# A five-layer decoder kernel: a causal mask moved to VectorE, set-up memsets moved to GpSimd, slot places and ranks changed, two banks for the last exponentials

### What does this kernel compute?

```python
# layer 2, causal attention (layer 0 has the same mask)
scores = jnp.einsum('bhqd,bhkd->bhqk', q, k) * HD ** (-0.5)
causal = jnp.tril(jnp.ones((T, T), bool))
scores = jnp.where(causal[None, None], scores, -jnp.inf)
attn = jax.nn.softmax(scores, axis=-1)
...
# layer 4: probabilities, weighted by a side input, then the router
gates = jax.nn.softmax(tokens @ wg)
expert_idx = jnp.argmax(gates, axis=-1)
```

### What does the change do?

Five things change. The causal mask of units 19 to 23 (layer 2) is added by VectorE to the bank after the scores, instead of by TensorE ahead of them. The ranks within a slot change: in layer 4 VectorE's weighting now follows the other steps of its slot. The table of places changes in every layer. The exponentials of the last unit alternate between their own buffer and the banks of the maxima. Memsets and token copies of the first block move from VectorE to GpSimd, most of them behind the barrier.

```diff
+MASK_ADDED = range(2 * 8 + 3, 3 * 8)
-ENDS, MASK, EXP, TRIM, MAX, WEIGHT, OTHER, MIX = range(8)
+ENDS, MASK, EXP, TRIM, MAX, WEIGHT, OTHER, MIX = 0, 1, 2, 4, 3, 6, 5, 7
...
-        {"H": -20, "T": -17, "q": -16, "q end": -15, "k": -14, "k end": -14, "sums": -13, "spread": -10, "split": -8,
-         "stack": -6, "v": -4, "v end": -4, "shift": 8, "y0": 21, "y1": 21, "yT": 24, "w": 26, "w end": 26,
-         "scaled": 27, "Tf": 28, "gate": 28, "e0": 29, "e2a": 30, "route": 30, "down0": 30, "e3a": 31, "e2b": 31,
-         "e3b": 32, "e2c": 33, "down3": 34, "e1a": 34, "e1b": 35, "down2": 35, "down1": 36, "normf": 38},
+        {"H": -20, "T": -17, "q": -16, "q end": -15, "k": -14, "k end": -14, "sums": -13, "spread": -10, "split": -7,
+         "stack": -5, "v": -4, "v end": -4, "shift": 8, "y0": 20, "y1": 21, "yT": 23, "w": 24, "w end": 26,
+         "scaled": 26, "Tf": 28, "gate": 29, "e0": 29, "e2a": 30, "route": 30, "down0": 31, "e3a": 31, "e2b": 31,
+         "e3b": 32, "e2c": 33, "down3": 34, "e1a": 35, "e1b": 35, "down2": 35, "down1": 36, "normf": 39},
...
-                put(at(p), MASK, "max mask", u, p)
+                if u not in MASK_ADDED:
+                    put(at(p), MASK, "max mask", u, p)
...
-            for k in range(2):
-                dve.memset(QKS[k][:, :, :, :].bitcast(F32), 1.0)
-            dve.memset(ones_b[:, :], 1.0)
-            dve.memset(CLEAR[:, 0:TOKEN], 0.0)
-            dve.memset(CLEAR[:, TOKEN:WIDE], 1.0)
-            dve.wait_ge(tokens_in, 16)
-            for b in range(B):
-                dve.tensor_copy(XR[b][:, :, TOKEN].bitcast(I32), tokens[:, b, :])
-                dve.memset(XR[b][:, :, TOKEN + 1:WIDE], 0.0)
+            dve.memset(QKS[0][:, :, :, :].bitcast(F32), 1.0)
...
+    EXPBANK = [ESLOT[0][:, :, :, :], MSLOT[0][:, :, :].rearrange("p a (k q) -> p a k q", k=TT)]
+    def exp_bank(u, p):
+        return p % 2 if u == UNITS - 1 else 0
...
         def slot_for_exp(u, p):
-            n = PAIRS * u + p
-            if n >= ESLOTS:
-                pe.wait_ge(*exped.at(*divmod(n - ESLOTS, PAIRS)))
+            at = exp_bank(u, p)
+            if at == 1 and p == 1:
+                for a in range(2):
+                    pe.wait_ge(*maxima_read(u, PAIRS - 1, a))
+            if at in last_in_exp:
+                pe.wait_ge(*exped.at(*last_in_exp[at]))
+            last_in_exp[at] = u, p
+            return EXPBANK[at]
...
+            clear = l not in MASKED or u in MASK_ADDED
...
+                if u in MASK_ADDED:
+                    diagonal = ps.rearrange("p (n k) -> p n k", k=P)[:, 0:2 * TT:2, :]
+                    then(dve.tensor_tensor(diagonal, diagonal, causal_q[:, :].unsqueeze(1).to_broadcast([P, TT, P]), ALU.add))
...
-        pool.memset(QKS[2][:, :, :, :].bitcast(F32), 1.0).then_inc(*stack_ones(2))
+        for k in range(1, RING):
+            pool.memset(QKS[k][:, :, :, :].bitcast(F32), 1.0).then_inc(*stack_ones(k))
+        pool.memset(ones_b[:, :], 1.0)
...
```

More of the change, by code:

```diff
@@ L123, in schedule @@
     PLACE = (
[L124 to L127, removed]
[7 rows of a table removed]
[L135 to L139, removed]
+        {"T": -12, "q": -10, "q end": -9, "k": -9, "k end": -8, "stack": -7, "v": -3, "v end": -3, "shift": 8,
+         "y0": 20, "y1": 21, "yT": 24, "w": 26, "w end": 26, "norm": 37},
+        {"context": -21, "context sums": -14, "centre": -14, "H": -14, "T": -12, "TC": -11, "q": -10, "mask": -10,
+         "q end": -10, "k": -8, "k end": -8, "mask row": -8, "xb": -6, "stack": -6, "v": -4, "v end": -4, "shift": 8,
[7 rows of a table added]
+         "norm": 29},
+        {"keys": -16, "masks": -15, "T": -13, "q": -10, "q end": -10, "k": -9, "k end": -8, "stack": -6,
+         "turn masks": -6, "xb": -6, "v": -4, "v end": -3, "group": 1, "shift": 8, "y0": 21, "y1": 21, "yT": 23,
+         "w": 26, "w end": 26, "norm": 29, "even": 30, "xT": 30, "even rows": 31, "logits": 32, "chances": 32,
+         "rank": 34, "scatter": 35, "out": 38},
     )
@@ L303, in attention_layers @@
     ident_in = semaphore("ident_in")
-    tokens_in = semaphore("tokens_in")
     tables_in = semaphore("tables_in")
@@ L350, in _ @@
             sp.wait_ge(ident_in, 16)
-            sp.wait_ge(consts_in, 16 * (len(EARLY) - 1))
+            sp.wait_ge(consts_in, 16 * len(EARLY))
             sp.wait_ge(small_in, 16 * len(SMALL))
@@ L358, in _ @@
             for dst, name in EARLY:
-                act.dma_start(dst.ap(), t[name]).then_inc(tokens_in if name == "tokens" else consts_in, 16)
+                act.dma_start(dst.ap(), t[name]).then_inc(consts_in, 16)
             act.wait_ge(ident_in, 16)
@@ L479, in _ @@
         last_in_max = {}
+        last_in_exp = {}
         turn_of = {"banks": BANKS - 1}
@@ L608, in mask_for_exp @@
         def mask_for_exp(u, p):
-            slot_for_exp(u, p)
-            ps = ESLOT[(PAIRS * u + p) % ESLOTS]
+            ps = slot_for_exp(u, p)
             for a in range(2):
@@ L623, in scores_for_max @@
                 for a, h in enumerate((2 * p, 2 * p + 1)):
-                    ps = slot_for_max(u, p, a) if l not in MASKED and qt == 0 else MAXBANK[max_bank(u, p, a)]
+                    ps = slot_for_max(u, p, a) if clear and qt == 0 else MAXBANK[max_bank(u, p, a)]
                     mm = pe.matmul(ps[:, first:first + m], queries(u, h, k)[:, qt * P:(qt + 1) * P],
-                                   keys(u, h, k)[:, 0:m], start=l not in MASKED, stop=l not in MASKED or qt == TT - 1,
+                                   keys(u, h, k)[:, 0:m], start=clear, stop=clear or qt == TT - 1,
                                    skip_group_check=l in CAUSAL)
@@ L643, in scores_for_exp @@
                 pe.wait_ge(*shift_in[u % RING][1].at(u))
-            if l != 4:
-                slot_for_exp(u, p)
-            ps = ESLOT[(PAIRS * u + p) % ESLOTS]
+            ps = slot_for_exp(u, p) if l != 4 else EXPBANK[exp_bank(u, p)]
             k = shift_rows(l)[1]
@@ L790, in _ @@
                 pe.wait_ge(*dve_step.at("one_hot", u))
+                pe.wait_ge(*pool_step.at("settings"))
                 ps = bank("rank", u)
@@ L895, in exponentials @@
                 free[k] = [mixing(u, p)]
-            n = PAIRS * u + p
             act.wait_ge(*exp_filled.at(u, p))
-            ps = ESLOT[n % ESLOTS]
+            ps = EXPBANK[exp_bank(u, p)]
             if l in CAUSAL:
@@ L1312, in centred @@
             a.then_inc(*pool_step("x", u))
-        pool.memset(QKS[2][:, :, :, :].bitcast(F32), 1.0).then_inc(*stack_ones(2))
+        for k in range(1, RING):
+            pool.memset(QKS[k][:, :, :, :].bitcast(F32), 1.0).then_inc(*stack_ones(k))
+        pool.memset(ones_b[:, :], 1.0)
+        pool.memset(CLEAR[:, 0:TOKEN], 0.0)
+        pool.memset(CLEAR[:, TOKEN:WIDE], 1.0).then_inc(*pool_step("settings"))
+        for b in range(B):
+            pool.tensor_copy(XR[b][:, :, TOKEN].bitcast(I32), tokens[:, b, :])
+            a = pool.memset(XR[b][:, :, TOKEN + 1:WIDE], 0.0)
+        a.then_inc(*pool_step("tokens"))
         for step, u, n in ORDER:
@@ L1334, in _ @@
                     pool.wait_ge(*cleared.at(3))
+                pool.wait_ge(*pool_step.at("tokens"))
                 pool.wait_ge(*dve_step.at("slots", u))
@@ L1408, in stack @@
                 sp.wait_ge(*exp_filled.at(u - RING, PAIRS - 1))
-            elif u == 2:
-                sp.wait_ge(*stack_ones.at(2))
+            elif u > 0:
+                sp.wait_ge(*stack_ones.at(u))
             for j, (a, b) in enumerate(zip(Q_PARTS, K_PARTS)):
@@ L1506, in _ @@
             elif step == "clear":
+                sp.wait_ge(*pool_step.at("settings"))
                 sp.dma_start(slots_dram.rearrange("(k n p) c -> p k n c", p=P, k=4)[:, n, :, :],
```

### What did one profiled run look like?

The page is one execution under the profiler, slowest core; times in us unless marked ns, Lnnn a source line. Parts: engine busy times, 40 slices in busy tenths (PEclk is TensorE's granted clock), DMA queues, the critical chain, the costliest instruction groups (busy, mean ns, idle before and its releaser), DMA issues. The chain is left out here.

```text
span 1589.1 us, 29162 instructions
## 1 busy us (share of the span) xinstructions
PE 1466.9 (92%) x11259; PEld 1095.6 (69%) x11296; DVE 951.3 (60%) x2026; ACT 835.8 (53%) x1396; POOL 520.6 (33%) x697
## 2 busy tenths in 40 slices
PE   4999889999999999999999999999999999867997
PEld 3666556666668787888788887866655555446997
DVE  3677667766563334343434534487678888746886
ACT  1355556666555465545546455465544444426764
POOL 2135665512230122031221202152322322433666
PEclk8999989999999999999999999999999999978999
DMA  5778667754350202202020110245666443005451
GB/s 111 114 124 177 123 115 130 127 96 62 53 78 2 40 14 41 41 8 41 1 41 16 27 36 13 42 76 109 113 169 120 82 82 64 34 32 199 136 174 54
DMA packets 98169, 123.84 MB, mean 78 GB/s; under 512 B 7788, under 2 KB 88179, under 8 KB 95472
## 3 DMA queue, kind: packets, MB, share of 16 engines
q1 hardware_dynamic: 94320, 116.74, 37.5%
q0 software_dynamic: 1984, 4.09, 0.8%
q10 hardware_dynamic: 1728, 1.14, 0.3%
HBM read 48.79 MB, written 9.51 MB: 37 GB/s over the span
## 5 line engine op out<-in xcount | busy, mean ns | idle before, releaser
L903 ACT ACTIVATE probs<-eslot 128x1024 f32<-128x1024 f32 x192 | 196.8, 1025 | 149.5 <-PE eslot L651 125.7
L1085 DVE TENSOR_REDUCE mx<-mslot 128x4 f32<-128x1024 f32 x128 | 156.4, 1222 | 136.5 <-PE mslot L625 136.1
L1322 POOL TENSOR_SCALAR_AFFINE_SELECT probs<-probs 128x512 f32<-128x512 f32 x128 | 83.0, 650 | 414.3 <-ACT probs L901 414.1
L1079 DVE TENSOR_REDUCE mx_blocks<-mslot 128x3 f32<-128x384 f32 x214 | 110.7, 551 | 164.2 <-PE mslot L625 151.9
L651 PEld LDWEIGHTS eslot<-stack 50*128 50x128 f32 (+1 forms) x1280 | 96.7, 187 | 106.6 <-issue 91.5
L651 PE MATMUL eslot<-stack 50*128 50x256 f32 (+2 forms) x1280 | 155.3, 321 | 5.2 <-ACT probs L903 3.4
L625 PE MATMUL mslot<-stack 48*128 48x256 f32 (+2 forms) x1110 | 137.7, 293 | 12.9 <-DMA stack<-split 9.6
L901 ACT ACTIVATE probs<-eslot 128x512 f32<-128x512 f32 (+1 forms) x256 | 111.6, 489 | 67.9 <-PE eslot L651 66.8
L665 PE MATMUL bank<-probs,v 128*32 128x256 f32 (+1 forms) x2048 | 128.6, 363 | 9.1 <-POOL probs L1322 5.6
L1293 POOL TENSOR_SCALAR ave<-amv 128x2 f32<-128x2 f32 x64 | 15.8, 248 | 315.9 <-DVE amv L1002 230.3
L713 PE MATMUL bank<-hidden,l 128*128 128x256 f32 x512 | 114.2, 381 | 0.0
(11 more groups left out here) (233 smaller groups left out, 3346.1 us busy)
## 6 DMA issues: line engine op xcount, KB each, us to landing
stack<-split SPq DMA_DIRECT2D x240, 256.0 KB
w<-in_w SPq DMA_DIRECT2D x16, 1024.0 KB, 5.1
slot_rows<-hTf SPq DMA_DIRECT2D x4, 650.0 KB, 8.8
slot_rows_sb<-slot_rows SPq DMA_DIRECT2D x4, 650.0 KB, 6.2
expert_rows<-slot_rows SPq DMA_DIRECT2D x8, 260.0 KB, 2.7
xb<-in_x SPq DMA_DIRECT2D x8, 256.0 KB, 9.2
l<-in_l SPq DMA_DIRECT2D x2, 1024.0 KB, 10.0
qk<-in_ctx SPq DMA_DIRECT2D x8, 256.0 KB, 5.9
```

The costliest lines, as they stand in the source:

```text
L903: e = act.activation(PR[:, k, :, :, :].rearrange("p a k q -> p (a k q)"), ps[:, :, :, :].rearrange("p a k q -> p (a k q)"), ACT.Exp, scale ...
L1079: m = dve.tensor_reduce(MC[:, :, a, p], ps[:, 0:3 * P].rearrange("p (n k) -> p n k", k=P), AX.X, ALU.max)
L1085: dve.tensor_reduce(MX[:, :, :, p].rearrange("p q a -> p a q"), MSLOT[0][:, :, :].rearrange("p a (q k) -> p a q k", q=TT), AX.X, ALU.max)\
L1322: pool.affine_select(diagonal, diagonal, [[0, 2 * TT], [1, P]], ALU.is_ge, 0.0, base=0, channel_multiplier=-1)\
```

### What were the times without the change?

| | before |
|---|---|
| median of 3 runs | 1600.32 us (1598.06 to 1602.95) |
| profiled execution | 1590.84 us, its span 1589.1 us |
| TensorE busy in the span | 1466.9 us, 92% |
| VectorE busy | 951.3 us, 60% |
| ScalarE busy | 835.8 us, 53% |
| GpSimd busy | 520.6 us, 33% |
| maxima of one head in a causal layer (L1079) | 214 in the trace, mean 551 ns |
| weighting of a pair in layer 4 (L1251) | 64, mean 1285 ns |

### Did it help?

The kernel now needs 1.6% less time.

| | before | after |
|---|---|---|
| median | 1601.63 us (1598.06 to 1608.23) | 1574.83 us (1572.25 to 1577.8) |
| ratio to before | | 0.984, interval 0.9811 to 0.9869 |
| span of the traced execution | 1589.1 us; a second trace 1605.6 us | 1574.8 us |

The change saves 26.8 us, 1.6%; 16 us were forecast, to 1584 us. The forecast named none of the main saving.

The account below looks back on a forecast made before the run. TensorE was taken to bound the kernel nearly everywhere. Masks 12, start 3.5, last unit 2 and places 0 sum to 17.5 us, cut to 16 us for waits behind them: 1584 us, range 1573 to 1595 us.

Parts of the forecast that it names:

- The start: First block: without VectorE's memsets, GpSimd's memsets and the loads set the barrier at some 7.5 us; 3.5 us saved.
- the two banks: Last unit: TensorE waits 0.43 us for an exponential in perhaps half of eight pairs; 2 us saved.
- TensorE bounds the stretch of the experts: Middle, layer 2's maxima beside the experts: what leaves TensorE comes off the end; what VectorE gets is hidden.
- The masks taken off TensorE: Units 19 to 23: 80 matmuls leave TensorE, some 0.3 us a pair, 40 pairs; about 12 us, at most 17.
- VectorE would not stall TensorE: Masked units: add and maximum take VectorE about 2 us a slot; at 3 to 4 tenths it has that time.
- Places: mostly shifts by one slot: Table of places: the shifts are counted as 0, with an uncertainty of 6 us.
- The feared loss of up to 26 us: Layer 4: the values' product waits for VectorE's later weighting, 0.4 us in each of 64 pairs; time 1610 us.

### Why was the prediction right in its direction and short by 11 us?

The main cause of the measured 26.8 us (1601.63 to 1574.83 us), by what each part saved alone on the kernel before, is one number in the table of places: the gate of layer 2's experts went from slot 28, where the transposes that it needs stand just ahead of it, to slot 29. TensorE waited for ScalarE's copy of these transposes eight times, 1.03 us seven times and 2.21 us once, and part of the following matmuls ran at half clock. Moved alone on the kernel before, this number saved 23.2 us (1603.7 to 1580.5 us); in the traces 9.8 us of that are idle time and 8.5 to 13.2 us, by which trace of before is taken, are the same matmuls at a higher clock.

Put back alone in the kernel after, this number cost 8.5 us (1574.8 to 1583.3 us), less than the 11.3 us that the masks saved alone: the waits came back, most of the half clock did not. So the parts do not add up, and what the gate's slot is worth depends on the rest of the table. From the kernel with the old places (1593.0 us) to the kernel after with one place of layer 1 corrected (1559.7 us) places and ranks gave 33.3 us, of which the gate is 8.5 to 23 us by these two measurements; no run isolates the rest.

That the time lay inside the forecast's 1573 to 1595 us is partly luck. The start and the two banks, counted at 5.5 us, gave nothing that can be measured, and among the places a large gain and a loss of 15 us, neither of them foreseen, cancelled in part.

- TensorE bounds the stretch of the experts, so what leaves it shortens the kernel: right. The stretch from unit 18's to unit 27's maxima went from 586.9 to 558.4 us. (TensorE's slices of before were read as 9 from the second to the 35th; the fifth, sixth and 35th are 8.)
- The masks taken off TensorE, at 0.3 us a pair or 12 us: right in size. The masks alone saved 11.3 us (1603.7 to 1592.4 us). That VectorE would not stall TensorE was nearly right: 1.1 us of waiting with the masks alone, 2.5 us in after.
- The memsets taken out of the first block, at 3.5 us: too large. TensorE started at 10.55 instead of 11.11 us. VectorE did hold the barrier before, until 10.8 us, but the loads, which the forecast put at some 7.5 us without a row, came right behind it: the last of them, the router's matrix, landed at 10.4 us, and at 10.0 us in after.
- The two banks for the last unit's exponentials, at 2 us: not what happened. The waits that they could remove were 0.8 and 1.0 us in the two traces of before, in four waits. With masks, memsets and banks changed, but the old places and ranks, the kernel took 1593.0 us, no less than with the masks alone. The tail was 6.4 us shorter in after than in before, but in the kernel with banks and old places it was longer than before (76.2 against 73.8 us). So this came with places and ranks, with which TensorE's wait for the norm of the units before the last fell from 12.9 to 7.5 us (11.2 us in before); which place or rank did it is open.
- "Places: mostly shifts by one slot, which I count as 0 with an uncertainty of 6 us": this is the step that failed. Places and ranks were worth 18 us (1593.0 to 1574.8 us), and they hold both signs: the gate's slot above, and the slot of layer 1's rescaled rows (the normalised tokens that GpSimd scales ahead of TensorE's transposes), which lost 15 us. These rows had moved behind the centring of the context in the same slot of GpSimd, and TensorE waited 12.0 us for them in eight waits; one slot earlier, the kernel took 1559.7 us. The gate's wait stood in the trace of before, as the only large wait of TensorE among the experts, labelled "issue".
- The feared loss of up to 26 us, VectorE's weighting behind the other steps of its slot in layer 4: it did not show. The time between the maxima of two units there is the same or up to 0.7 us shorter in after, apart from unit 39 (30.2 to 28.1 us, but 28.1 us in the first trace of before too).

On the clock, the Trainium skill, page "TensorE: Matmul & The Clock Gate", section "A second HAM failure mode: psum-queue depth-cycling", tells of a kernel whose TensorE idled briefly between groups of matmuls and whose clock swung between the two levels for it. The trace of before agrees (1.03 us of waiting, then a granted clock of 0.66 in 5 us), while in the kernel after with the gate put back the clock stayed at 1.00 in the 4 us behind seven of the eight waits.

### What carries over to other kernels?

Where one engine is full, list its waits by line before counting a reordering as nothing: a repeated wait of a microsecond between a producer and a reader that stand next to each other is removed by one slot of other work between them, and the same list for the new order shows the waits that it makes. Price such a wait from below: on a full TensorE the clock behind it can cost as much again (8.5 to 13.2 us beside 9.8 us of waiting in one kernel, 2.6 beside 8.3 us in another).

### What did the runs show of the hardware that was not expected?

Eight waits of about 1 us cost 23 us in one kernel and 8 to 11 us in another, with the waits themselves alike (9.5 and 8.3 us in all); most of the difference lies in the granted clock of the matmuls behind them, which fell below 1 behind four of the eight waits in the one and behind one of the eight in the other. In the first block, two casts of 128x128 on VectorE took 1.63 and 1.62 us in after, where they began while GpSimd's memsets of V ran, and 0.22 us each in before, where those had ended; no run tests whether the memsets are the reason. And the first microseconds decide little: TensorE started 0.56 us sooner in after, and unit 0's maxima were done at 51.5 us there, at 51.5 and 52.5 us in the two traces of before.
